# A graph kernel whose node pass is split in two: first dense and normalisation moved between the edge stages

### Which function is being tuned?

```python
x_norm = layernorm(x) * ln_g + ln_b
q, k, v = x_norm @ Wq + bq, x_norm @ Wk + bk, x_norm @ Wv + bv       # 8 heads
att = softmax over the edges of one origin of (q[src] . k[dst]) * SCALE * edge_attr_8
x = layernorm(x + x + (segment_sum(att * v[dst], src) @ W1 + b1) @ W2 + b2)
for W0, W1, b in ((W0_1, W1_1, b1), (W0_2, W1_2, b2)):               # h = x at first
    h = relu(node_vec[:, None] * (h @ W0) + segment_sum(edge_weight[:, None] * (h @ W1)[src], dst) + b)
x = layernorm(x + (h + x) * 0.5)
```

### Which lines change?

The node pass becomes two parts. The first (`first_dense`) loads x, adds the constant, normalises, multiplies by the first dense weight, adds the bias, and stores the normalised row and the product side by side in `pairs_of_nodes` in DRAM, 4 KB a node; 20 of its tiles stand between the steps of the scan, 60 in the first neighbour sums, three to each of its 20 steps. The attention stage stores such pairs for its rows in `pairs_by_src`; the hidden stage loads them and scatters them over the nodes' pairs. The first neighbour sums are kept on the chip (`totals`) and added in DRAM by accumulating scatters in the second sums. The last part loads a pair of each node and does the second dense product. Nodes without an edge now have index E, a row of `neigh2` that holds the bias, so their gather is no longer skipped. Several loops are unrolled, several index copies are gone, and the split of the last two weights is moved from the attention stage to the first neighbour sums; the weight of the first dense and some biases are prepared in setup.

```diff
-    x_new = dram("x_new", (E, D), F32)
     z_rows = dram("z_rows", (E, D), F32)
     z2_rows = dram("z2_rows", (E, D), F32)
-    neigh = dram("neigh", (E, 2 * D), F32)
-    neigh1 = dram("neigh1", (E, D), F32)
-    slot_src = dram("slot_src", (N, 1), I32)
+    halves = dram("halves", (2 * N + E, D), F32)
+    pairs_of_nodes = halves[0:2 * N, :].rearrange("(n h) d -> n (h d)", h=2)
+    pairs_by_src = dram("pairs_by_src", (E, 2 * D), F32)
+    neigh1 = dram("neigh1", (E + 1, D), F32)
+    neigh2 = dram("neigh2", (E + 1, D), F32)
...
-                    nc.gpsimd.iota(far[:, :], [[0, NT]], base=FAR, channel_multiplier=0).then_inc(made, 1)
+                    nc.gpsimd.iota(far[:, :], [[0, NT]], base=E, channel_multiplier=0).then_inc(made, 1)
...
+        def first_dense(nm, sb, tp, mm):
...
+                def load(a):
+                    b4 = a.buf(4)
+                    if not a.early(4):
+                        sp.wait_ge(o_x1, a.t - 3)
+                    for rows in PARTS:
+                        sp.dma_start(xt[b4][rows, :], tile_rows(x, a)[rows, :]).then_inc(o_in[b4], 16)
+                def store(a):
+                    b4 = a.buf(4)
+                    sp.wait_ge(o_m, a.t + 1)
+                    for rows in PARTS:
+                        sp.dma_start(tile_rows(pairs_of_nodes, a)[rows, :], pair[b4][rows, :]).then_inc(o_out[b4], 16)
+                at(load, a.later(6))
+                at(store, a.later(-1))
...
+                    nc.gpsimd.tensor_tensor(xt[b4][:, :], xt[b4][:, :], half_c[:, :], ALU.add).then_inc(o_y, 1)
...
+                    nc.scalar.activation(pair[b4][:, 0:D], xt[b4][:, :], ACT.Identity, scale=rs[b][:, 1:2], bias=rs[b][:, 2:3])\
+                        .then_inc(o_x1, 1)
...
+                def keep(a):
+                    b, b4 = a.buf(), a.buf(4)
+                    dve.wait_ge(o_mm, a.t + 1)
+                    nc.vector.scalar_tensor_tensor(pair[b4][:, D:2 * D], mm[b][0:T, :], diag[:, 0, bass.ds(a.t, 1)], neigh_b[:, 0:D],
+                                                   ALU.mult, ALU.add).then_inc(o_m, 1)
...
+            def on_tensor(pe, a):
+                def turn(a):
+                    b4 = a.buf(4)
+                    pe.wait_ge(o_x1, a.t + 1)
+                    if not a.early(1):
+                        pe.wait_ge(o_lo, a.t)
+                    transpose_tile(tp, pair[b4][:, 0:D], ident).then_inc(o_t, 1)
+                def dense(a):
+                    b = a.buf()
+                    pe.wait_ge(o_lo, a.t + 1)
+                    if not a.early(2):
+                        pe.wait_ge(o_m, a.t - 1)
+                    product(mm[b], hi[b], lo[b], dense1_w).then_inc(o_mm, 1)
+                at(turn, a.later(1))
+                at(dense, a)
+            return on_sync, on_gpsimd, on_scalar, on_vector, on_tensor
+        SCAN_TILES = 20
...
+                dense_tiles(o_tensor, pe, -1, 0)
                 turn_w1(0)
+                dense_tiles(o_tensor, pe, 0, 2)
                 product_w12(0)
                 turn_w1(1)
+                dense_tiles(o_tensor, pe, 2, 3)
...
+                dense_tiles(o_tensor, pe, 9, SCAN_TILES)
...
-                    pool.dma_start(later_w[:, :, :], weight_rows(rows)).then_inc(a_w, 16)
-                    pool.wait_ge(a_w, 16 * i + 16)
-                    nc.gpsimd.tensor_copy(w[0][:, :, :], later_w[:, :, :]).then_inc(a_w_hi, 1)
-                    pool.wait_ge(a_w_hi, i + 1)
-                    nc.gpsimd.tensor_tensor(w[1][:, :, :], later_w[:, :, :], w[0][:, :, :].bitcast(F32), ALU.subtract).then_inc(a_w_lo, 1)
...
+            PER = (NT - SCAN_TILES) // ET
...
+                for c in range(-4, ET):
+                    at(carried, Tile(None, c, 4, ET))
+                    at(own_sums, Tile(None, c + 2, 4, ET))
+                    at(keys, Tile(None, c + 4, 4, ET))
+                    dense_tiles(o_tensor, pe, c)
...
+                        sp.dma_start(pair[b4][rows, :], pairs_by_src[bass.ds(a.t * T, T), :][rows, :]).then_inc(h_in[b4], 16)
...
+                def send(a):
+                    b4, n = a.buf(4), a.use(4)
+                    pool.wait_ge(h_in[b4], MOVED * n + MOVED)
+                    alone(pool)
+                    pool.indirect_dma_start(pairs_of_nodes, bass.IndirectOffsetOnAxis(ap=place_i[:, SLOT, a.t:a.t + 1], axis=0), pair[b4][:, :], None,
+                                            bounds_check=bound["N"], oob_is_err=False).then_inc(h_sent[b4], 16)
...
-                def fill(a):
-                    b4 = a.buf(4)
-                    if not a.early(4):
-                        act.wait_ge(h_pre, a.t - 3)
-                    nc.scalar.activation(nb[b4][:, :], neigh_b[:, 0:D], ACT.Copy).then_inc(h_fill, 1)
...
+                def add_neigh(t):
+                    alone(pool)
+                    pool.indirect_dma_start(halves, bass.IndirectOffsetOnAxis(ap=dplace[:, DHALF, t:t + 1], axis=0), totals[:, t, :], None,
+                                            bounds_check=bound["H"], oob_is_err=True, compute_op=ALU.add).then_inc(c_add, 16)
+                for t in range(8):
+                    fetch(t)
+                for t in range(ET):
+                    add_neigh(t)
+                    if t + 8 < ET:
+                        fetch(t + 8)
+                pool.wait_ge(c_add, 16 * ET)
...
+                        sp.dma_start(pair[b8][rows, :], tile_rows(pairs_of_nodes, a)[rows, :]).then_inc(t_in[b8], 16)
...
+                    pool.indirect_dma_start(nb[t % 4][:, :], None, neigh2, bass.IndirectOffsetOnAxis(ap=slots[:, t:t + 1], axis=0),
+                                            bounds_check=bound["E"], oob_is_err=False).then_inc(t_nb[t % 4], 16)
...
+                def hidden(a):
+                    b, b4, n = a.buf(), a.buf(4), a.use(4)
+                    dve.wait_ge(t_mm, a.t + 1)
+                    dve.wait_ge(t_nb[b4], 16 * n + 16)
+                    nc.vector.scalar_tensor_tensor(h2[b][:, :], mm[b][0:T, :], diag[:, 1, bass.ds(a.t, 1)], nb[b4][:, :],
+                                                   ALU.mult, ALU.add).then_inc(t_h2, 1)
...
+                    transpose_tile(tp[b], pair[b8][:, D:2 * D], ident).then_inc(t_t, 1)
+                def dense(a):
+                    b = a.buf()
+                    pe.wait_ge(t_lo, a.t + 1)
+                    if not a.early(2):
+                        pe.wait_ge(t_h2, a.t - 1)
+                    product(mm[b], hi[b], lo[b], dense2_w).then_inc(t_mm, 1)
+                def step(a):
+                    at(turn, a.later(1))
+                    at(dense, a)
+                tiles(pe, step, NT, UN, before=1)
```

More of the change, by code:

```diff
@@ L78, in exists @@
     def exists(self):
-        return self.turn is not None or 0 <= self.c < self.count
+        return self.turn is not None or self.first <= self.c < self.count
 def tiles(eng, step, count, unroll=2, before=0, after=0, skip=0):
@@ L554, in _ @@
                     project_scalar(act, (-3, 0))
+                    act.wait_ge(late_w[0], 16)
+                    for k in range(KC):
+                        last = nc.scalar.activation(dense1_w[0][:, k, :], stage[0][:, k, :], ACT.Copy)
+                    last.then_inc(d1_high, 1)
                 @block.gpsimd
@@ L627, in _ @@
                     project_tensor(pe, True)
+                    pe.wait_ge(late_in, 80)
+                    pe.wait_ge(late_w[1], 16)
+                    pe.wait_ge(bias_done, 2)
+                    for k in range(KC):
+                        last = nc.tensor.matmul(bias_ps[1][0:T, :], b1_col[:, k:k + 1].to_broadcast([P, T]), stage[1][:, k, :],
+                                                start=(k == 0), stop=(k == KC - 1))
+                    last.then_inc(half_mm, 1)
             end_part()
@@ L734, in high @@
                     for k in range(KC):
-                        last = nc.scalar.activation(loads[i][1][0][:, k, :], stage[i][:, k, :], ACT.Copy)
-                    last.then_inc(s_hi, 1)
+                        nc.scalar.activation(loads[i][1][0][:, k, :], stage[i][:, k, :], ACT.Copy).then_inc(s_hi, 1)
                 def high_w1(m):
@@ L836, in _, with wide_keys, wide_values @@
                 nc.vector.reciprocal(rec_den[:, :, :], rec_den[:, :, :])
+                dense_tiles(o_vector, dve, 8, 10)
                 low_w12(3)
+                dense_tiles(o_vector, dve, 10, SCAN_TILES + 1)
             @block.tensor
             def _(pe):
[L841 to L858, removed]
-                last.then_inc(s_cmm, 1)
+                def wide_keys(b):
+                    if b:
+                        pe.wait_ge(s_ev, b)
+                    for q in range(QT):
+                        t = QT * b + q
+                        last = nc.tensor.transpose(wide[0][0:R, q * T:(q + 1) * T],
+                                                   near[:, t, SRC - WS:SRC - WS + 1].to_broadcast([T, R]), ident[0:T, 0:T])
+                    last.then_inc(s_tk, 1)
```

(182 more changed lines are left out.)

984 lines of the change are left out of this document (418 added, 566 removed).

### What did one profiled run look like?

One profiled execution on the slowest core, in us unless ns is written; L12 is line 12 of the kernel. 1 busy time (PEld: TensorE's weight loads), 2 busy tenths in 40 slices (PEclk: granted clock), 3 DMA queues, 4 the chain that ended last, 5 costly groups with the idle time before them and its releaser, 6 DMA issues. The chain is left out here.

```text
span 1461.4 us, 20135 instructions
## 1 busy us (share of the span) xinstructions
PE 1192.0 (82%) x5136; PEld 890.6 (61%) x5136; DVE 871.3 (60%) x1946; ACT 628.0 (43%) x1059; POOL 752.7 (52%) x803
## 2 busy tenths in 40 slices
PE   2588888937699999554379465799999999999997
PEld 1366666716488888311168222588877787777776
DVE  2555555545566665122133233488888888888886
ACT  2344444422244443111044111456666666666663
POOL 7066666444664665532043433666666666665651
PEclk8699999967699999777589677799999999999999
DMA  8133333250446543244323443243434333333332
GB/s 203 43 83 85 87 90 87 68 148 0 81 98 108 92 106 100 72 136 146 112 68 91 119 117 107 60 107 97 108 96 110 98 102 102 102 103 102 105 83 65
DMA packets 144549, 141.96 MB, mean 97 GB/s; under 512 B 87018, under 2 KB 87183, under 8 KB 144252
## 3 DMA queue, kind: packets, MB, share of 16 engines
q1 hardware_dynamic: 56545, 91.30, 21.8%
q0 software_dynamic: 86592, 47.60, 14.8%
q10 hardware_dynamic: 1364, 2.50, 0.8%
HBM read 131.70 MB, written 61.74 MB: 132 GB/s over the span
## 5 line engine op out<-in xcount | busy, mean ns | idle before, releaser
L1634 POOL DMA_INDIRECT xb<-x_new,n_idx x80 | 102.3, 1279 | 137.8 <-DMA xb<-in_x 122.4
L1419 PE MATMUL c_sum<-c_g,c_match 125*125 125x512 f32 x80 | 63.0, 882 | 91.8 <-issue 53.1
L1642 POOL DMA_INDIRECT nb<-neigh,n_idx x80 | 104.5, 1307 | 63.3 <-issue 35.2
L186 PE MATMUL n_mm<-w_slot_hi,n_hi 128*125 128x512 f32 x320 | 133.4, 417 | 0.9 <-DVE n_lo L1771 0.9
L186 PE MATMUL n_mm<-w_dense_hi,n_hi 128*125 128x512 f32 x320 | 129.5, 405 | 3.1 <-PEq L156 3.1
L186 PE MATMUL n_mm<-w_dense_lo,n_hi 128*125 128x512 f32 x320 | 129.0, 403 | 0.0
L186 PE MATMUL n_mm<-w_dense_hi,n_lo 128*125 128x512 f32 x320 | 128.5, 401 | 0.0
L186 PE MATMUL n_mm<-w_slot_hi,n_lo 128*125 128x512 f32 x320 | 127.1, 397 | 0.0
L186 PE MATMUL n_mm<-w_slot_lo,n_hi 128*125 128x512 f32 x320 | 126.7, 396 | 0.0
L1787 DVE SCALAR_TENSOR_TENSOR n_s<-n_h,n_x 125x512 f32<-125x512 f32 x80 | 115.6, 1445 | 0.2
L1650 POOL TENSOR_TENSOR n_y<-xb,half_c 125x512 f32<-125x512 f32 x80 | 103.6, 1295 | 16.3 <-ACT n_x L1677 13.8
(11 more groups left out here) (268 smaller groups left out, 3361.6 us busy)
## 6 DMA issues: line engine op xcount, KB each, us to landing
xb<-in_x SPq DMA_DIRECT2D x80, 224.0 KB
out<-n_res SPq DMA_DIRECT2D x80, 224.0 KB
neigh<-c_res SPq DMA_DIRECT2D x60, 250.0 KB
vrow<-by_src SPq DMA_DIRECT2D x20, 224.0 KB
xrow<-x_by_src SPq DMA_DIRECT2D x20, 224.0 KB
x_new<-u SPq DMA_DIRECT2D x20, 224.0 KB
z_rows<-z SPq DMA_DIRECT2D x20, 224.0 KB
z_rows<-h_z SPq DMA_DIRECT2D x20, 224.0 KB
```

What stands on the lines that cost most here:

```text
L186: last = nc.tensor.matmul(bank[0:T, :], a[:, k, 0:T], b[:, k, :], start=(n == 0), stop=(n == 3 * KC - 1))
L1419: nc.tensor.matmul(sum_ps[b4][0:T, :], match[b4][:, 0, :], g[b4][:, :], start=True, stop=False)
L1634: pool.indirect_dma_start(xb[b4][:, :], None, x_new, bass.IndirectOffsetOnAxis(ap=pidx[b8][:, 0:1], axis=0), bounds_check=bound["E"], oob_ ...
L1642: pool.indirect_dma_start(nb[b4][:, :], None, neigh, bass.IndirectOffsetOnAxis(ap=pidx[b8][:, 1:2], axis=0), bounds_check=bound["E"], oob_ ...
```

### How fast was the old version?

| | us |
|---|---|
| profiled execution, span | 1461.4 |
| timed, median | 1467.09 |
| TensorE busy in it | 1192.0 (82%) |
| VectorE busy | 871.3 (60%) |
| GpSimd busy | 752.7 (52%) |
| node pass, 918 to 1461 | 543 |

### What was predicted before the run?

The prediction took the old node pass as TensorE-bound and the new final pass as set by DMA traffic. Its terms, 5 + 56 - 7 + 131 + 40 - 22 - 232 = -29, took 1467 to about 1435 us, range 1360 to 1510.

### Faster or slower?

Run time went up by 9.7%.

The changed kernel takes 1607.15 us (median of 4, 1604.56 to 1609.98) beside 1465.66 us for the kernel before in the same comparison: 1.0971 times the time, 95% interval 1.0945 to 1.0996. It is 141.5 us slower, where 29 us less was forecast.

A forecast was written before the change was run, and what follows sets the result against it.

The forecast's parts named there:

- 29 us less: Whole kernel: the stage changes sum to -29 us, so 1467 becomes about 1435 us; faster was given 0.64.
- The first sums at 262 us: First neighbour sums, taking in 60 node tiles: 58.5 + 60 x 3.25 us plus start and waits, 262 us (+131).
- The forecast's own way to slower: DMA contention: a final tile takes 4.3 us, first sums 285 us, kernel near 1505 us; slower overall had 0.24.
- The scan at 125 us: Scan, taking in 20 node tiles: 41.6 + 20 x 3.25 us plus about 18 us of waits, 125 us (+56).
- The last part at 311 us, by DMA traffic: Final node pass: 1 MB per tile, 3.7 us above 3.25 of TensorE; 80 x 3.7 + 15 = 311 us (-232).
- The hidden stage at 112 us, by traffic: Hidden stage: about 1.5 MB moved per tile, 5.5 us (5.9 by the rates) instead of 3.6; 112 us (+40).
- The second sums at 88 us: Second neighbour sums: lose waits between batches of four, gain 20 accumulating scatters; 88 us (-22).
- Setup (+5): Setup: gets some weight work, +5 us.
- attention (-7): Attention stage: loses its last weight splits on GpSimd, -7 us.
- a fear of the forecast: Final node pass: a tile takes 4.3 us because all rows without an edge read the same default row.

### Why was the prediction wrong?

The main cause of the 141.5 us is a serial loop in the first dense, the part of the node work that was moved into the scan and the first neighbour sums. SyncE issues the load of a tile before the store of an older one; that load waits for a normalisation, which waits for the store issued before to land. So only one store is under way at a time and a tile takes 6.0 us where TensorE needs 3.25. With a fifth buffer for the pairs, nothing else changed, the kernel took 1470 us instead of 1607, and the first neighbour sums 258 us instead of 380; with only the two transfers exchanged it took 1502.7 us.

- **The first sums at 262 us.** This step failed: they took 380. The forecast added TensorE's busy time (58.5 + 60 x 3.25 us) and 8.5 us for start and waits, and had no term for the order of loads and stores on SyncE or for the depth of the ring of buffers. With the fifth buffer the stage took 258 us and the scan 134, so the sum of busy times was near. The forecast's own way to slower was contention for the DMA engines; they were 52% busy in that stage, and with the two transfers exchanged the rate there rose from 159 to 207 GB/s.
- **The scan at 125 us** measured 154, and 134 with the fifth buffer: the same cause for 20 us, and about 10 us more of waits than the 18 that were added.
- **The last part at 311 us, by DMA traffic.** The forecast was 80 tiles at 3.7 us of traffic and a start. The size was right (317), the reason half right, and the hit is in part luck. A loop between VectorE and ScalarE of 3.66 us a tile lay just beside the traffic limit: a fifth less traffic alone gave 2 us, the closing normalisation one step later, which cuts the loop, gave 10 us alone, and both gave 39 us (313 to 274).
- **The hidden stage at 112 us, by traffic.** It took 128. The forecast took 5.5 us a tile, less than its own rates give: 5.9 by its text, 6.2 if the 1.5 MB go half to the direct queue at 287 GB/s and half to the software queue at 220, as the code has it, and 20 tiles of 6.2 us are 123 us. Leaving out the scatter, with the waits for it, gave back 41 us (130 to 89). So the traffic was the right term and mis-sized; a share of those waits in it stays open.
- **The second sums at 88 us** measured 94, and 99 to 102 in the kernels with other edits; why is open. Setup (+5) and attention (-7) came out as forecast.
- **The balance.** With the fifth buffer the change is worth nothing: 1470 us beside 1469. It saves 230 us in the node pass and 16 in attention and second sums, and pays 65 us in the scan, 127 in the first sums, 55 in the hidden stage and 5 in setup. The forecast of 29 us less was thus about 35 us too kind even there: the hidden stage 15 us, the second sums 13, the scan 9 and the last part 2, against 4 to the good in the first sums. With the fifth buffer, the exchanged transfers and the later closing normalisation together the kernel took 1456.25 us beside 1470.32, 1% less than the kernel before (0.9846 to 0.9938).

### What carries over to other kernels?

When several kinds of transfer share one queue, draw the loop: what does each transfer wait for, and what stands in front of it? A ring of n buffers is n deep only if no transfer ahead of a store waits for something that the store before it has to release. Here issuing the store first gave back 104 us, and one buffer more, in the old order, 137. Work moved into an idle stage costs the longer of its own time and such a loop, here 6.0 us a tile against 3.25, however idle the stage was. And a stage whose DMA share is 0.98 can have a second limit at the same time: take the limits away one at a time and together before naming one.

### What did the runs show of the hardware that was not expected?

VectorE's sum of two operands in on-chip memory (125 x 512 and 125 x 512, f32) took 1445 ns on average in the old node pass, with a range of 675 to 2246 ns; there GpSimd adds a constant to tiles as well. The same operation took 681 ns (median of 80) in the new last part, where GpSimd only issues gathers:

```profile
L1787 DVE SCALAR_TENSOR_TENSOR n_s<-n_h,n_x x80: 675/1484/2246, 942.7 to 1455.2; 125x512 f32<-125x512 f32 x80
...
L1932 DVE SCALAR_TENSOR_TENSOR t_s<-t_h,t_pair x80: 679/681/740, 1311.2 to 1600.2; 125x512 f32<-125x512 f32 x80
```

The trace of the kernel before shows what the sum waits for. Two cases, GpSimd's addition (L1650) and the VectorE sum (L1787) beside it:

```profile
1002.60 1.29 POOL L1650 TENSOR_TENSOR n_y<-xb,half_c 125x512 f32<-125x512 f32 x1
1008.56 1.29 POOL L1650 TENSOR_TENSOR n_y<-xb,half_c 125x512 f32<-125x512 f32 x1
...
1002.43 2.01 DVE L1787 SCALAR_TENSOR_TENSOR n_s<-n_h,n_x 125x512 f32<-125x512 f32 x1
1009.50 0.91 DVE L1787 SCALAR_TENSOR_TENSOR n_s<-n_h,n_x 125x512 f32<-125x512 f32 x1
```

The additions end at 1003.89 and 1009.85, the sums at 1004.44 and 1010.41, 0.55 and 0.56 us later. In 73 of the 80 tiles the two overlap, and in all 73 the sum ends 0.55 to 0.57 us after the addition does; in the last 7 tiles no addition runs beside it, and it takes 0.68 to 0.69 us.

The Trainium skill, SBUF — State Buffer, section "SBUF: two separate sides", says that a VectorE operation with two inputs in SBUF and a GpSimd operation that reads SBUF shut each other out of a shared port for a whole instruction. The 73 cases agree for VectorE: the sum ends a fixed time after the addition, also in the 8 of them, as at 1002.43, in which its record begins up to 0.34 us before the addition's (GpSimd's starts are rough in such a profile). That GpSimd is held up too, no row here shows: its 80 additions took 1255 to 1312 ns throughout.

The last part also bears on a fear of the forecast, that a tile would take 4.3 us there because all nodes without an edge read the same default row. It took 3.66 us in the steady part of the changed kernel. With the closing normalisation one step later, the rate in the last part reached 271 GB/s at a DMA share of 1.00, with rows of 2 and 4 KB; with the reads of the default row left out as well, it was 240 GB/s at a share of 0.88, which is 273 GB/s at full share. By this measure the repeated row cost no more than its bytes.
